# Routing, experts and combining of each expert layer as one program per engine instead of three stages

**Profiler page.** One profiled execution on the slowest core, in us unless ns is written; L12 is line 12 of the kernel. 1 busy time (PEld: TensorE's weight loads), 2 busy tenths in 40 slices (PEclk: granted clock), 3 DMA queues, 4 the chain that ended last, 5 costly groups with the idle time before them and its releaser, 6 DMA issues. The chain is left out here.

```text
span 1555.0 us, 22953 instructions
## 1 busy us (share of the span) xinstructions
PE 1208.1 (78%) x6323; PEld 946.3 (61%) x6324; DVE 825.9 (53%) x2484; ACT 420.2 (27%) x1027; POOL 824.4 (53%) x853
## 2 busy tenths in 40 slices
PE   1057999995997399944799999999560599999953
PEld 0055777774886277732688888887460366766721
DVE  7466787752566455526765655562473133333338
ACT  1222433334342033326122222211110122222234
POOL 1557777740156544436677777777177422221239
PEclk8569999997998599965899999999655699999955
DMA  6333333325222433355333333333484422221173
GB/s 161 100 96 97 101 96 97 99 65 113 67 63 76 133 110 110 105 146 150 100 104 103 103 105 102 106 103 106 166 282 132 134 64 64 61 71 58 42 163 98
DMA packets 115824, 165.25 MB, mean 106 GB/s; under 512 B 33788, under 2 KB 83161, under 8 KB 115712
## 3 DMA queue, kind: packets, MB, share of 16 engines
q0 software_dynamic: 40768, 88.21, 19.3%
q1 hardware_dynamic: 72651, 73.07, 17.4%
q10 hardware_dynamic: 2308, 2.80, 0.8%
HBM read 121.42 MB, written 43.11 MB: 106 GB/s over the span
## 5 line engine op out<-in xcount | busy, mean ns | idle before, releaser
L1065 POOL DMA_INDIRECT arena<-xn_dram,shared x270 | 266.1, 986 | 97.3 <-issue 78.9
L1998 POOL DMA_INDIRECT y_dram<-shared,y_row x116 | 112.6, 970 | 273.0 <-DVE shared L1969 251.0
L599 POOL DMA_INDIRECT arena<-xn_dram,shared x180 | 191.6, 1064 | 59.7 <-issue 51.5
L1542 POOL DMA_INDIRECT slots_in<-tok,pos_in x100 | 121.1, 1211 | 143.0 <-DVE pos_in L1682 106.3
L1929 ACT ACTIVATE work<-bank,vecs 128x128 f32<-128x128 f32 x352 | 103.6, 366 | 336.2 <-PE bank L1887 330.9
L1880 PE MATMUL bank<-arena,work 128*128 x464 | 174.5, 505 | 17.0 <-DVE work L1953 14.4
L1894 PE MATMUL bank<-arena,work 128*128 x704 | 173.5, 383 | 3.5 <-DMA arena<-in_L_ffn_w_dram 3.5
L1894 PEld LDWEIGHTS bank<-arena,work 128*128 128x128 f32 x704 | 125.7, 192 | 18.1 <-issue 5.5
L1135 PE MATMUL bank<-arena 128*125 128x256 f32 x540 | 131.8, 381 | 4.7 <-DMA arena<-xn_dram,shared 4.3
L1880 PEld LDWEIGHTS bank<-arena,work 128*128 128x128 f32 x464 | 84.3, 195 | 64.1 <-issue 58.3
L1156 PE MATMUL bank<-tok,arena 125*125 125x256 f32 x500 | 121.0, 382 | 0.0
(11 more groups left out here) (311 smaller groups left out, 2183.8 us busy)
## 6 DMA issues: line engine op xcount, KB each, us to landing
arena<-in_L_ffn_w_dram SPq DMA_DIRECT2D x32, 512.0 KB, 8.7
work<-slots_in SPq DMA_DIRECT2D x116, 129.0 KB
arena<-xn_dram,shared POOLq DMA_INDIRECT x450, 2.8
arena<-y_dram SPq DMA_DIRECT2D x4, 1344.0 KB
arena<-in_L_ffn_w_dram SPq DMA_DIRECT2D x16, 256.0 KB, 4.4
slots_in<-zero_rows SPq DMA_DIRECT2D x26, 129.0 KB, 3.2
xn_dram<-xres SPq DMA_DIRECT2D x5, 625.0 KB
xres<-in_x_dram SPq DMA_DIRECT2D x5, 560.0 KB
```

Source lines behind the costliest of these rows:

```text
L599: nc.gpsimd.indirect_dma_start(out=rows16[:, slot, 0:2 * D], out_offset=None, in_=xn16_dram[:, :], in_offset=bass.IndirectOffsetOnAxis(ap= ...
L1065: nc.gpsimd.indirect_dma_start(out=ring[:, slot, :], out_offset=None, in_=xn_dram[:, :], in_offset=bass.IndirectOffsetOnAxis(ap=win_src[:, ...
L1542: nc.gpsimd.indirect_dma_start(out=slots_in[:, :], out_offset=bass.IndirectOffsetOnAxis(ap=pos_in[:, t, k:k + 1], axis=0), in_=tok_t[:, t, ...
L1998: nc.gpsimd.indirect_dma_start(out=y_dram[:, :], out_offset=bass.IndirectOffsetOnAxis(ap=y_row[:, 2 * q + w:2 * q + w + 1], axis=0), in_=y ...
```

**Old kernel.**

| | before |
|---|---|
| time, median of 3 (lowest to highest) | 1556.62 us (1554.61 to 1562.12) |
| the profiled execution: its own time, span | 1556.68 us, 1555.0 us |
| TensorE busy (matmul) | 1208.1 us, 78% |
| VectorE, GpSimd, ScalarE busy | 825.9, 824.4, 420.2 us |
| mean granted TensorE clock | 0.867 of full speed |

**Task.**

```python
def _L0_ffn_ref(input_embeddings, router_w, w1, b1, w2, b2):
    ...
        logits = tokens.astype(jnp.float32) @ router_w.astype(jnp.float32).T
        probs = jax.nn.softmax(logits, axis=-1)
        rw, re = jax.lax.top_k(probs, TOP_K)
        if TOP_K > 1:
            rw = rw / jnp.maximum(rw.sum(-1, keepdims=True), 1e-12)
        ...
        out = tokens
        for e in range(E):
            h = jax.nn.gelu(tokens @ w1[e] + b1[e], approximate=False)
            y = h @ w2[e] + b2[e]
            out = out + combine[:, e:e + 1] * y
        return out
...
edge_index = jnp.stack([src, dst])
x = x + _L0_gnn_ref(_layernorm(x, axis=-1), edge_index, ...)
x = x + _L0_ffn_ref(_layernorm(x, axis=-1)[None], ...)[0]
x = x + _L1_gnn_ref(_layernorm(x, axis=-1), edge_weight, src, dst, ...)
x = x + _L1_ffn_ref(_layernorm(x, axis=-1)[None], ...)[0]
```

**Change tried.** In each layer the three functions return their five programs (class Programs) instead of making a block, and a new function `moe` runs the three programs of each engine one after the other inside one block. The stage ends within a layer are gone; six semaphores (s_tiles, s_weights, s_routed, s_result, s_sum, s_v) hand over between the parts. Besides that:

- The second weights of the first layer's experts are all loaded during its routing, after the last product of the graph layer. The graph weights (wraw) are loaded at the start of its experts; L1_ffn_gamma is loaded at the end of the second layer's experts.
- The single large addition to xres on GpSimd becomes 25 additions of one tile, two behind each pair of scatters in the first four loop groups, which GpSimd's program has written out.
- The copy of transposed rows on VectorE stands ahead of the index arithmetic instead of behind it. The Gelu activation that loads the function table stands once ahead of the loop instead of in every group.
- In combining, the graph weights' transposes come behind the first two groups of the others, and in the first layer one in four second additions moves from GpSimd to VectorE.

The diff without changes of indentation, cut to its core:

```diff
-        fbet_bc = view(shared, 0, [D])
+        fbet_bc = zero_rows[:, 0:D]
...
 dispatch:
-            with nc.Block() as block:
+            block = Programs()
...
                     for e in range(E):
                         sp.dma_start(w1s[:, e * DC * F:(e + 1) * DC * F].rearrange("p (c f) -> p c f", c=DC),
                                      w1[e].rearrange("(c p) f -> p c f", p=128)).then_inc(s_wl, 16)
+                if first:
+                    sp.wait_ge(s_y, T)
                     for e in range(early):
                         sp.dma_start(w2s[:, e * FC * D:(e + 1) * FC * D].rearrange("p (c d) -> p c d", c=FC),
                                      w2[e].rearrange("(c p) d -> p c d", p=128)).then_inc(s_wl, 16)
...
                     pool.wait_ge(s_sc, 16 * 2 * T)
+                pool.sem_inc(s_routed, 1)
...
                     link(nc.vector.tensor_scalar(tile_row[:, 0:NT], tcount, float(E * REGION), None, ALU.add))
+                dve.sem_inc(s_tiles, 1)
...
                     link(nc.vector.tensor_tensor(comb, picked[:, :, 0, :], picked[:, :, 1, :], ALU.add))
+                dve.sem_inc(s_weights, 1)
+            return block
 experts_stage:
+            LEAST = -(-(-(-2 * N // 128) - TAIL) // G)
...
+            AHEAD = 4
+            ROWS_EACH = 2
+            assert AHEAD < LEAST and AHEAD * (G // 2) * ROWS_EACH >= T
...
-            def groups(eng, body, engine=None):
+            def groups(eng, body, engine=None, ahead=0):
...
-                    n = eng.value_load(tile_groups[0:1, 0:1], min_val=1, max_val=(NT - TAIL) // G)
-                    with eng.Fori(0, n) as i:
+                n = eng.value_load(tile_groups[0:1, 0:1], min_val=LEAST, max_val=(NT - TAIL) // G)
+                for i in range(ahead):
+                    step(i, G, True)
+                with eng.Fori(ahead, n) as i:
                         step(i, G, True)
                     step(n, TAIL, False)
...
 sync:
+                sp.wait_ge(s_tiles, 1)
+                sp.wait_ge(s_routed, 1)
...
                     if layer == 1:
                         sp.dma_start(fbet_bc, L1_ffn_beta.partition_broadcast(128)).then_inc(s_gb, 16)
-                        sp.dma_start(fgam_bc[:, :], L1_ffn_gamma.partition_broadcast(128)).then_inc(s_gb, 16)
+                    sp.wait_ge(s_weights, 1)
...
+                if layer == 0:
+                    sp.dma_start(wraw, L1_gnn_W.rearrange("(o p) i -> p o i", p=128)).then_inc(s_v, 16)
...
 tensor:
+                pe.wait_ge(s_tiles, 1)
...
+                    if not more:
+                        pe.wait_ge(s_oc, 2 + i * (G // 2) + count // 2)
...
 scalar:
+                nc.scalar.activation(scal[:, 0:1], eps[0:1, :], act_fn).then_inc(s_table, 1)
+                act.wait_ge(s_table, 1)
+                act.wait_ge(s_tiles, 1)
...
-                        if act_fn is ACT.Gelu:
-
-                            nc.scalar.activation(scal[:, 0:1], eps[0:1, :], act_fn).then_inc(s_table, 1)
-                            act.wait_ge(s_table, i + 1)
...
 vector:
                         dve.wait_ge(s_xt, i * G + w + 2)
+                    dve.wait_ge(s_h, i * G + w + 2)
+                    nc.vector.tensor_copy(xT[:, w % S:w % S + 2, :],
+                                          psum[4 + w % S // 2][:, :].rearrange("p (w d) -> p w d", w=2)).then_inc(s_xc, 1)
                         dve.wait_ge(s_stored, i * (G // 2) + w // 2 + 1)
...
-                        dve.wait_ge(s_h, i * G + w + 2)
-                        nc.vector.tensor_copy(xT[:, w % S:w % S + 2, :],
-                                              psum[4 + w % S // 2][:, :].rearrange("p (w d) -> p w d", w=2)).then_inc(s_xc, 1)
...
-                            dve.wait_ge(s_sum, 1)
...
 gpsimd:
-                    if layer == 0:
-                        pool.tensor_tensor(xres[:, :, :], xres[:, :, :], tok[:, :, :], ALU.add).then_inc(s_sum, 1)
-                    else:
-                        pool.wait_ge(s_gb, 32)
-                        pool.tensor_tensor(xres[:, :, :], xres[:, :, :], fbet_bc[0:P, :].unsqueeze(1).broadcast_to([P, T, D]), ALU.add).then_inc(s_sum, 1)
+                pool.wait_ge(s_tiles, 1)
+                if layer == 1:
+                    pool.wait_ge(s_gb, 16)
+
+                def more_rows(t):
+
+                    other = tok[:, t, :] if layer == 0 else fbet_bc[0:P, :]
+                    pool.tensor_tensor(xres[:, t, :], xres[:, t, :], other, ALU.add).then_inc(s_sum, 1)
...
                             for w in range(2):
                                 nc.gpsimd.indirect_dma_start(
                                     out=y_dram[:, :], out_offset=bass.IndirectOffsetOnAxis(ap=y_row[:, 2 * q + w:2 * q + w + 1], axis=0),
                                     in_=y_out[:, q % 2, w, :], in_offset=None).then_inc(s_yo[q % 2], 16)
+                        if isinstance(i, int) and i < AHEAD:
+                            for t in range(ROWS_EACH * (i * (G // 2) + q), min(T, ROWS_EACH * (i * (G // 2) + q + 1))):
+                                more_rows(t)
                             if q:
                                 pool.wait_ge(s_yo[(q - 1) % 2], (i * (G // 4) + (q - 1) // 2 + 1) * 32)
                                 pool.sem_inc(s_stored, 1)
...
-                    groups(pool, body)
+                groups(pool, body, ahead=AHEAD)
+                pool.sem_inc(s_result, 1)
+            return block
 combine:
             def on_pool(t):
-                return first or t % 2 == 0
+                return t % 4 < 3 if first else t % 2 == 0
...
                 def _(sp):
+                sp.wait_ge(s_result, 1)
...
-                    if first:
-
-                        pe.wait_ge(s_v, 32)
...
+                pe.wait_ge(s_weights, 1)
                     comb_transposes(0)
                     comb_transposes(1)
+                if first:
+
+                    pe.wait_ge(s_v, 16)
...
                     act.dma_start(b2e, b2).then_inc(s_b2, 16)
+                if not first:
+                    act.wait_ge(s_sum, T)
+                    act.dma_start(fgam_bc, L1_ffn_gamma.partition_broadcast(128)).then_inc(s_gam, 16)
                     if first:
-                        act.dma_start(wraw, L1_gnn_W.rearrange("(o p) i -> p o i", p=128)).then_inc(s_v, 16)
                         act.dma_start(gb_bc, L1_gnn_b.partition_broadcast(128)).then_inc(s_v, 16)
+                    act.wait_ge(s_v, 32)
...
+                pool.wait_ge(s_sum, T)
                     first_rows(0)
...
         def expert_weights(layer, E, F):
 
             if layer == 0:
-                return view(arena, 27304, [E * DC * F]), view(arena, 0, [E * (F // 128) * D]), 0
+                return view(arena, 27304, [E * DC * F]), view(arena, 0, [E * (F // 128) * D]), E
...
+        def moe(layer, E, F, w1, w2, b2, softmax_first, act_fn):
+
+
+            s_tiles = sem("s_tiles"); s_weights = sem("s_weights"); s_routed = sem("s_routed"); s_result = sem("s_result")
+            s_sum = sem("s_sum"); s_v = sem("s_v")
+            route = dispatch(layer, E, F, w1, w2, softmax_first, s_tiles, s_weights, s_routed)
+            part[0] += 1
+            apply = experts_stage(layer, E, F, w1, w2, act_fn, s_tiles, s_weights, s_routed, s_result, s_sum, s_v)
+            part[0] += 1
+            add_up = combine(layer, E, moe_tiles(E), b2, s_weights, s_result, s_sum, s_v)
+
+            with nc.Block() as block:
+                @block.sync
+                def _(sp):
+                    route.on_sync(sp)
+                    apply.on_sync(sp)
+                    add_up.on_sync(sp)
...
-        dispatch(0, E0, F0, L0_ffn_w1, L0_ffn_w2, True)
-        end_stage()
-        experts_stage(0, E0, F0, L0_ffn_w1, L0_ffn_w2, ACT.Gelu)
-        end_stage()
-        combine(0, E0, moe_tiles(E0), L0_ffn_b2)
+        moe(0, E0, F0, L0_ffn_w1, L0_ffn_w2, L0_ffn_b2, True, ACT.Gelu)
...
-        dispatch(1, E1, F1, L1_ffn_w1, L1_ffn_w2, False)
-        end_stage()
-        experts_stage(1, E1, F1, L1_ffn_w1, L1_ffn_w2, ACT.Relu)
-        end_stage()
-        combine(1, E1, moe_tiles(E1), L1_ffn_b2)
+        moe(1, E1, F1, L1_ffn_w1, L1_ffn_w2, L1_ffn_b2, False, ACT.Relu)
```

More of the change, by code:

```diff
@@ new lines, in _, with batch_norm, roots, copies @@
+            @block.scalar
+            def _(act):
+                def batch_norm(b):
+                    for m in range(HC):
+                        part = h1T[:, m, EDGE[b] * P:EDGE[b + 1] * P]
+                        nc.scalar.activation(part, part, ACT.Relu, bias=bn_shift[:, m:m + 1],
+                                             scale=bn_scale[:, m:m + 1]).then_inc(s_norm, 1)
+                if first:
+                    act.dma_start(b2g_bc, L0_gnn_b2.partition_broadcast(128)).then_inc(s_w2, 16)
+                    act.wait_ge(s_bn, HC)
+                    nc.scalar.activation(bn_shift[:, :], bnmv[:, :, 1], ACT.Sqrt, bias=eps[:, :]).then_inc(s_bns, 1)
+                    act.wait_ge(s_bn, HC + 4)
```

(171 more changed lines are left out.)

1089 lines of the change are left out of this document (481 added, 608 removed).

**Effect.** Faster: a run takes 1.8% less time than it did.

| | before | changed |
|---|---|---|
| time, median | 1556.12 us (10 runs, 1553.05 to 1562.12) | 1528.35 us (9 runs, 1524.80 to 1533.68) |
| ratio to before, 95% interval | | 0.9821 (0.9804 to 0.9838) |
| the profiled execution: its own time, span | 1556.68, 1555.0 us | 1535.09, 1533.4 us |
| mean granted TensorE clock | 0.867 | 0.872 |

The change makes the kernel 27.8 us faster. The profiled execution of the changed kernel was longer than all nine of its timed ones, so its span shows 21.6 of those 27.8 us.

What follows compares the result with a forecast made beforehand. Bound by hand-overs between parts, then TensorE in the expert loops and GpSimd or row loads in combining. 2.7 + 8 + 3 + 7 + 8 - 5 + 1 = 25 us saved, less 3 us: 1535 us, range 1524 to 1546.

Steps and rivals of the forecast that it cites:

- Ends before the experts: Routing to experts: removing the stage ends saves 2.7 us in the first layer, about 3 us in the second.
- The 7.98 us that VectorE's small operation took: Start of the first layer's experts: cutting up and spreading GpSimd's 12.64 us addition takes it off this path, saving 8 us.
- Turns after the experts: Last scatter's end to first row load, 7.5 us before: 3.5 us saved in each layer.
- Graph weights and bias: First layer's combining: with these fetched earlier, the row loads set the start, worth about 8 us more.
- The ring of GpSimd's additions: First layer's expert loop: result copy, hand-over, scatters and pieces make about 5 us against a 4.33 pace; about 5 us lost.
- A Gelu table load in every round: Expert loops: a table load may now stand ahead of each round's first activation, 3 us lost.
- Copying ahead of the index arithmetic: VectorE in the experts: copying transposed rows before the index arithmetic returns 1 us.
- The strongest way to a slower end: Table load on the path every round, GpSimd's pieces holding VectorE up every pair, row loads no earlier: about 1568 us.

**Why the prediction was right, and which steps missed.**

The forecast was 1535 us with a range of 1524 to 1546; 1528.35 us came out, 27.8 us saved where 21 were foretold. The main cause is the removal of the two stage ends between experts and combining. With these two alone put back the kernel took 1541.56 us, 13.2 us more than the changed kernel (15 by the ratios to before, whose intervals lie apart), about half of the gain. The turn from the last copy of results to the first load of result rows is 11.4 us in the kernel before and 5.5 without the stage end, in each layer, and in the first layer the small loads that combining needs are then no longer asked for beside the rows.

- **Ends before the experts, forecast 2.7 and about 3 us.** In the traces GpSimd's wait ahead of the first layer's experts fell by 2.0 us, from 4.70 to 2.73, and with the two ends put back the two routings grew by 2.3 and 1.8 us. In the whole time the gain is not shown: that kernel took 1527.09 us against 1528.35, with a ratio to before of 0.9834 against 0.9821. The prediction also lacked two costs. With the second expert weights loaded during the first routing, that routing took 151.8 to 153.4 us in four traces without a stage end behind it; with those loads back in the expert stage it took 148.8. And the program's tail, from GpSimd's last addition to the end, grew from 3.4 us in the kernel before to 7.2. In the second layer the changed kernel's trace has a routing only 0.9 us shorter and a start of the experts that is no shorter.
- **The 7.98 us that VectorE's small operation took, forecast 8 us.** The step was that the single addition to xres held VectorE's 128x2 operation and TensorE behind it. The mechanism was right, the size was off. With the addition in one piece again the first copy of results came 4.8 us later, and with the spread addition alone in the old kernel 3.9 us earlier. The wait of 7.98 us was not all TensorE's loss: TensorE transposed rows during a part of it and then waited 7.18 us; in the changed kernel it still stands 1.93 us ahead of its first product, in a wait whose cause the trace does not show. That product comes 5.2 us earlier after the first load of rows, not 8. The Trainium skill, page "SBUF — State Buffer", section "SBUF: two separate sides", says that VectorE with two SBUF inputs and GpSimd reading SBUF take turns at a shared pair of ports, each for its whole instruction. By that rule the small operation ends when the addition does; the trace agrees, in both kernels with one large addition (7.98 and 7.46 us for an operation that takes 0.15 us otherwise).
- **Turns after the experts, forecast 3.5 us each.** They gave 5.9 and 6.0 us. From the end of the last scatter to the first load of result rows 7.5 us passed in the kernel before and 1.6 us in the changed one: nearly all of that wait belonged to the stage end, where the forecast left about half of it standing.
- **Graph weights and bias, forecast 8 us more in the first layer.** The step was that with them fetched earlier the row loads would set the start. That came: scaling now starts 4.5 us after the first row load instead of 13.0. But combining shrank only by 5.7 us (57.1 to 51.5), as the row loads, still under way, set the pace next: ScalarE waited for them three times (7.2, 3.5 and 4.6 us). One in four additions moved from GpSimd to VectorE and the later transposes of the graph weights act in the same stretch, and no run separates them. What counts is the order, not how early: with the weights asked for 6.8 us ahead of the rows, at the end of the experts, combining took 50.7 us.
- **The ring of GpSimd's additions, forecast 5 us lost.** This step failed. The prediction had a ring of about 5 us against a pace of 4.33: result copy, two scatters, two additions, release of the result buffer, next copy. It took the release to wait for the additions, which stand ahead of it in GpSimd's program. In the changed kernel a result copy starts at 548.89 us while the additions run until 549.67. The release is an increment by itself, not attached to the additions, and did not wait for them. Made to wait for them, the ring closed: 1538.77 us, 10.4 us more, with spacings of 5.7 to 6.3 us against the 5 that were forecast. The Trainium skill, page "PSUM — Partial Sum Buffer", section "Engine vs sequencer instructions", says of such an instruction that the sequencer "only waits for prior instructions to be *dispatched* to the engine, not to complete". By that rule the additions do not delay the release; the trace of the changed kernel agrees, where the copy started 0.78 us before they ended.
- **A Gelu table load in every round, forecast 3 us lost.** It did not come. ScalarE's groups show:

```profile
L1923 ACT ACT_TABLE_LOAD x6 | 7.7, 1283 | 24.8 <-issue 24.8
```

```profile
L1963 ACT ACT_TABLE_LOAD x1 | 1.3, 1283 | 0.0
```

  The first line is of the kernel before, six loads at the Gelu activation of each round, the second of the changed kernel, one. The rounds of the first layer took about the same (19.12 and 19.19 us for the first, 18.97 in both for the fifth and 18.89 and 18.55 for the sixth, which have no additions), so the loads had cost a round little or nothing before.
- **Copying ahead of the index arithmetic, forecast 1 us gained.** Not isolated. With the spread addition alone in the old kernel, the first copy of results came 18.2 us after the first load of expert rows; in five kernels that also copy first, 16.4 to 17.6. That fits, but those kernels differ in the stage end or the early loads too.

The two losses that did not happen, 8 us, and the 5 us more from the turns outweigh what the smaller terms failed to give; so the time ended below the forecast and inside its range. The strongest way to a slower end needed the ring in every pair and the table load on the path; neither was there, and its 1568 us stood without a sum.

What stays open: of the 27.8 us, the two ends between experts and combining account for 13.2, by what their return cost. The addition in one piece cost 3.5 us when it was put back, and its pieces gave 7.9 us when they were put alone into the old kernel. What is left is not assigned by any run. The tail grows with the number of parts in the last block, 3.4 us for combining alone, 6.0 with the experts, 7.2 with routing too. The waits of SyncE's queue at the end of the last block show whom it waited for, before and changed:

```profile
SPq L2044 <- PEq L2044: 0.2, 1, 0.2
```

```profile
SPq L2320 <- PEq L2320: 3.5, 1, 3.5
```

It is TensorE's queue, idle by then for its matmuls; why it comes later is not shown. The start of the second layer's experts is also open: from the first load of rows to the first copy of results 28.0 us in the kernel before and 27.9 in the old kernel with the spread addition, 24.0 to 24.3 in four kernels that differ from the changed one in one part each, 25.8 in that with the single addition, but 28.3 in the changed kernel's own trace. There the late expert weights land last:

```profile
1213.93 3.78 PE L1936 MATMUL bank<-arena,work 128*128 x8 [3.57 <-DMA arena<-in_L_ffn_w_dram]
```

A part of the 27.8 us may lie in that stretch, and no run here isolates it.

**What to carry to other kernels.**

Take away first the stage end that stands behind a landing and ahead of loads: here two of four such ends carried 13 us, and the other two some 4 us in the traces and nothing that the times resolve. Ask for small loads that gate a stage ahead of its bulk loads (asked for beside them, a bias held combining up by 3 us here), and be wary of large loads where scatters are being issued: here they went with a routing 3 us longer. Before counting engine work as part of a ring, look whether the release is tied to that work's completion or only stands behind it in the program.

**What the runs showed of the hardware that I had not expected.**

- A semaphore increment by itself, behind two GpSimd additions of 1.32 us together, let another engine start 0.78 us before the additions ended. With a wait for the additions between them the next engine started 1.0 us after their end.
- One small load, asked for 0.6 us after the first row load, released its waiter 6 us later; ahead of the rows, the same bias was there in time (asked for at 663.6, used at the latest at 666.6).
- With expert weights being loaded just ahead of it and in it, the pause ahead of one group of GpSimd's scatters, late in the first routing, was 6.2 to 6.6 us in five traces, against 3.7 to 4.4 us in three without those loads:

```profile
492.00:497.00 5.00, 2.13 (x14) 1.60 (x13) 4.03 (x25) 1.21 (x3) 3.72 (x4) 0.87 0.97 303
497.00:502.00 5.00, 1.91 (x9) 1.73 (x8) 2.83 (x20) 0.73 (x1) 0.00 (x0) 0.50 0.73 236
```

  These are two windows of 5 us of the changed kernel: busy time of TensorE's matmuls and weight loads, VectorE, ScalarE and GpSimd, each with its count, then the granted clock, the DMA engines' share and GB/s. The pause runs from 496.6 to 503.1, so in the second window GpSimd did nothing. The traces show that loads and pause go together; what in the loads holds the scatters up is not shown.
